# Products 2 and 4 summed in the PSUM banks of 1 and 3, ScalarE keeping copies; three sets of two banks, outer products two blocks late

### What is the reference?

```python
g = group_norm(x, 32 groups, eps=1e-5)            # x: (16, 56, 56, 256), float32, no scale or shift
t = 0.7 * mean(abs(W))                            # W: (3, 3, 256, 256)
ternary = sign(sign(W + t) + sign(W - t))
alpha = sum(abs(W) where abs(W) > t) / count(abs(W) > t)
y = conv2d(g, alpha * ternary, stride 1, 'SAME')  # NHWC, HWIO
out = x + relu(y + b)
```

### What was edited?

A block has one set of two banks, and there are three sets, used in turn. Products 3 and 1 open the banks (`open_banks`); ScalarE copies both into SBUF (`copy_m13`); products 4 and 2 are added on top (`add_inner`), so the banks then hold M3 + M4 and M1 + M2. ScalarE copies M3 + M4 as well (`copy_p`, new). VectorE gets the differences as 2 * copy - bank in one instruction and reads the sums from the bank and from the copy: one instruction of 784 elements less for each block. Seeds are written over the same banks, and outer products 0 and 5 are added there two blocks late instead of one. The order on TensorE is open_banks(k), outer(k - 2), add_inner(k); open_banks(k) waits until ScalarE has taken the outer rows of block k - 3. The order of the work on ScalarE and VectorE is changed too, for the first image and in the steady loop. The two matmuls with zeros that opened the outer banks, and their memset, are gone.

```diff
-B_M31, B_Y0, B_Y3, B_M2A, B_M4, B_M2B, B_STATS = 0, 2, 3, 4, 5, 6, 7
+
+SETS = 3
+B_STATS, B_IDLE = 2 * SETS, 2 * SETS + 1
...
+        def bank_1(k):
+
+            return 2 * (k % SETS)
...
             for k in range(SUM_DVE):
                 c, image, j = place_of(k)
                 slot = k % YSLOTS
-                pool.wait_ge(relu_made, k + 1)
+                if k:
+                    pool.wait_ge(rows_left, k + 1)
+                else:
+                    pool.wait_ge(relu_made, 1)
...
-            def sum_excess():
-                for k in range(KH):
-                    act.wait_ge(ter_made, KH)
+            def sum_excess(k):
+                act.wait_ge(ter_made, k + 1)
+                if k == KH - 1:
                     act.wait_ge(lo_out_made, HALVES)
-                    act.activation(w_over[k], w_abs[k], ACT.Relu, bias=neg_thr[:, :], accum_out=totals[:, k, 0:1]
-                                   ).then_inc(excess_made, 1)
-
-            def count_kept():
-                for k in range(KH):
-                    act.wait_ge(excess_made, k + 1)
-                    act.activation(w_over[k], w_over[k], ACT.Sign, accum_out=totals[:, k, 1:2]).then_inc(excess_made, 1)
+                act.activation(w_over[k], w_abs[k], ACT.Relu, bias=neg_thr[:, :], accum_out=totals[:, k, 0:1]
+                               ).then_inc(excess_made, 1)
+
+            def count_kept(k):
+                act.wait_ge(excess_made, KH)
+                act.activation(w_over[k], w_over[k], ACT.Sign, accum_out=totals[:, k, 1:2]).then_inc(count_made, 1)
...
-            def copy_m31(k):
+
+            def copy_m13(k):
+                first = bank_1(k)
                 act.wait_ge(m31_done, k + 1)
                 if k >= 2:
                     act.wait_ge(qd_made, k - 1)
                 else:
                     act.wait_ge(u_in_made, 3)
-                act.activation(M31[:, k % 2], PS[:, B_M31:B_M31 + 2, 0:NPOS], ACT.Copy
-                               ).then_inc(m31_copied, 1)
+                act.activation(M13[:, k % 2], PS[:, first:first + 2, 0:NPOS], ACT.Copy).then_inc(m31_copied, 1)
+
+
+            def copy_p(k):
+                act.wait_ge(m4_done, k + 1)
+                if k >= 2:
+                    act.wait_ge(seeds_made, k - 1)
+                act.activation(P34[:, k % 2], PS[:, bank_1(k) + 1, 0:NPOS], ACT.Copy).then_inc(p_copied, 1)
...
+            def outer_banks(k):
+                return PS[:, bank_1(k):bank_1(k) + 2, 0:NPOS]
+
+            def relu_outer(k):
+                act.wait_ge(m05_done, k + 1)
+                c = k % 2
+                ins = act.activation(Y[:, k % YSLOTS, 0:TILE:TILE - 1], outer_banks(k), ACT.Relu,
+                                     bias=bias[:, c:c + 1], scale=alpha[:, :])
+                ins.then_inc(outer_relu_made if k >= SUM_DVE else rows_left, 1)
...
-            signs(0)
+            for k in range(KH):
+                signs(k)
             deviation(0)
-            signs(1)
-            signs(2)
+            sum_excess(0)
             high_first()
             sum_and_mean(2)
             sum_and_mean(3)
-            copy_m31(0)
+            copy_m13(0)
+            sum_excess(1)
             channel_squares(2)
+            copy_m13(1)
+            sum_excess(2)
+            copy_p(0)
+            channel_squares(3)
+            copy_p(1)
             group_mean(1)
-            channel_squares(3)
+            edges(2)
             spreads(1)
-            copy_m31(1)
-            sum_excess()
+            count_kept(0)
+            copy_m13(2)
             deviation(1)
-            edges(2)
-            keep_rows()
             high_inner(2)
             outer_scale(1)
-            copy_m31(2)
-            count_kept()
             high_outer(2)
+            keep_rows()
+            count_kept(1)
+            count_kept(2)
+            copy_m13(3)
+            copy_p(2)
             act.wait_ge(b_loaded, 16)
             act.wait_ge(alpha_step, 3)
             relu_first()
+            high_inner(3)
+            relu_inner(1)
+            relu_outer(1)
+            edges(3)
+            copy_p(3)
             sum_and_mean(4)
-            relu_inner(1)
             channel_squares(4)
-
-            for u in range(3, UNITS):
-                ahead = u + 2
+            sum_and_mean(5)
+            relu_inner(2)
+            copy_m13(4)
+            high_outer(3)
+            group_mean(2)
+
+            for u in range(4, UNITS):
                 even = u % 2 == 0
+                relu_outer(2 * u - 6)
+                copy_p(2 * u - 4)
+                relu_inner(2 * u - 5)
+                if u + 1 < UNITS:
+                    channel_squares(u + 1)
                 if even:
+                    spreads(u // 2)
+                    copy_m13(2 * u - 3)
                     deviation(u // 2)
-                relu_outer(2 * u - 5)
-                if even:
                     edges(u)
+                    relu_outer(2 * u - 5)
                     high_inner(u)
                     outer_scale(u // 2)
+                    copy_p(2 * u - 3)
+                    high_outer(u)
+                    relu_inner(2 * u - 4)
+                    copy_m13(2 * u - 2)
+                    if u + 2 < UNITS:
+                        sum_and_mean(u + 2)
                 else:
+                    copy_m13(2 * u - 3)
                     high_inner(u)
+                    relu_outer(2 * u - 5)
+                    relu_inner(2 * u - 4)
                     edges(u)
-                relu_inner(2 * u - 4)
-                copy_m31(2 * u - 3)
-                if ahead < UNITS:
-                    sum_and_mean(ahead)
-                if even:
+                    copy_p(2 * u - 3)
+                    if u + 2 < UNITS:
+                        sum_and_mean(u + 2)
                     high_outer(u)
-                    relu_outer(2 * u - 4)
-                    if ahead < UNITS:
-                        channel_squares(ahead)
-                else:
-                    if ahead < UNITS:
-                        channel_squares(ahead)
-                    relu_outer(2 * u - 4)
-                    high_outer(u)
-                relu_inner(2 * u - 3)
-                if not even and ahead < UNITS:
-                    group_mean(ahead // 2)
-                copy_m31(2 * u - 2)
-                if not even and ahead < UNITS:
-                    spreads(ahead // 2)
+                    copy_m13(2 * u - 2)
+                    if u + 2 < UNITS:
+                        group_mean((u + 2) // 2)
             for k in range(2 * UNITS - 4, BLOCKS):
-                relu_outer(k - 1)
-                relu_inner(k)
+                relu_outer(k - 2)
+                relu_inner(k - 1)
+                copy_p(k)
                 if k + 1 < BLOCKS:
-                    copy_m31(k + 1)
+                    copy_m13(k + 1)
+            relu_outer(SUM_DVE)
+            relu_inner(BLOCKS - 1)
...
-                slot = k % YSLOTS
-                m31 = M31[:, k % 2]
-                first = min(B_M4, m2_bank(k))
-                m42 = PS[:, first:first + 2, 0:NPOS]
-                at3 = place3(k)
-                p, s, q, d = PS_sum[:, at3], PS_sum[:, 1 - at3], QD[:, at3], QD[:, 1 - at3]
-
-                dve.wait_ge(m31_copied, k + 1)
-                dve.wait_ge(m24_done, k + 1)
+                slot, first = k % YSLOTS, bank_1(k)
+                sums_12, sums = PS[:, first, 0:NPOS], PS[:, first:first + 2, 0:NPOS]
+                p, d, q = P34[:, k % 2], QD[:, 0], QD[:, 1]
+
+                dve.wait_ge(m2_done, k + 1)
+                dve.wait_ge(p_copied, k + 1)
                 if k:
                     dve.wait_ge(seeds_made, k)
-                dve.tensor_tensor(PS_sum[:, :, :], m31, m42, ALU.add).then_inc(ps_made, 1)
+                dve.scalar_tensor_tensor(QD[:, :, :], M13[:, k % 2], 2.0, sums,
+                                         ALU.mult, ALU.subtract).then_inc(qd_made, 1)
                 if image is not None:
-                    scale_step(image, 2)
-                dve.tensor_tensor(QD[:, :, :], m31, m42, ALU.subtract).then_inc(qd_made, 1)
-                if image is not None:
-                    scale_step(image, 3)
+                    scale_step(image, 0)
                 if k >= YSLOTS:
                     dve.wait_ge(stored[slot], 16 * (k // YSLOTS))
-                dve.wait_ge(ps_made, k + 1)
-                dve.tensor_tensor(Y[:, slot, 2], s, p, ALU.subtract)
+                dve.tensor_tensor(Y[:, slot, 2], sums_12, p, ALU.subtract).then_inc(y2_made, 1)
+                if image is not None:
+                    scale_step(image, 1)
                 dve.wait_ge(qd_made, k + 1)
                 dve.scalar_tensor_tensor(Y[:, slot, 1], q, -0.5, d,
                                          ALU.mult, ALU.add).then_inc(y12_made, 1)
-                y0, y3 = B_Y0, B_Y3
-                if k == BLOCKS - 1:
-                    y0, y3 = B_M31, B_M31 + 1
```

(187 more changed lines are left out.)

### Where does the old version spend its time?

How to read it: one execution, slowest core, us unless ns; L and a number is a source line. 1 busy time by engine, 2 the same in 40 slices (tenths; PEclk the granted TensorE clock), 3 DMA queues, 4 the chain that set the end, 5 groups by cost and what they waited for, 6 DMA issues and landing times.

```text
span 811.8 us, 11769 instructions
## 1 busy us (share of the span) xinstructions
PE 772.5 (95%) x4706; PEld 458.8 (57%) x4706; DVE 766.4 (94%) x862; ACT 558.4 (69%) x647; POOL 55.5 (7%) x72
## 2 busy tenths in 40 slices
PE   0299999999999999999999999999999999999998
PEld 0155555556555555655555565555656555565554
DVE  7999999999999999999999999999999999999734
ACT  6899976676787666668866666876666687664312
POOL 0000000000000000000000000000000000000000
PEclk9999999999999999999999999999999999999999
DMA  6423886887867677778767778776776777555465
GB/s 275 158 81 104 224 233 155 213 224 205 232 184 227 162 219 202 205 207 223 216 172 194 210 208 234 187 221 168 194 214 208 211 216 215 153 124 141 134 147 171
DMA packets 24087, 155.66 MB, mean 192 GB/s; under 512 B 2784, under 2 KB 3296, under 8 KB 20064
## 3 DMA queue, kind: packets, MB, share of 16 engines
q1 hardware_dynamic: 15104, 105.13, 34.4%
q0 software_dynamic: 8928, 49.78, 34.0%
HBM read 103.52 MB, written 51.38 MB: 191 GB/s over the span
## 4 chain that ended last, share of the span: by engine, by line
PE 91%; ACT 0%; DVE 0%; issue 0%
PE PS L935 90%; PE PS L908 1%; ACT Y L352 0%; ACT Y L487 0%; DVE Y L901 0%
## 5 line engine op out<-in xcount | busy, mean ns | idle before, releaser
L935 PE MATMUL PS<-Z,filt 128*128 128x392 f16 (+1 forms) x4608 | 762.4, 327 | 0.0
L935 PEld LDWEIGHTS PS<-Z,filt 128*128 128x128 f16 x4608 | 447.3, 98 | 306.9 <-issue 1.7
L493 ACT ACTIVATE Y<-PS,bias,alpha 128x784 f32<-128x784 f32 x62 | 61.9, 999 | 149.1 <-PE PS L935 149.1
L729 DVE SCALAR_TENSOR_TENSOR Z<-U,scale,Z 128x3136 f16<-128x3136 f32 (+1 forms) x34 | 109.9, 3239 | 4.2 <-ACT Z L429 4.1
L322 POOL DMA_DIRECT2D Y<-x x62 | 53.8, 867 | 738.2 <-ACT Y L493 652.4
L429 ACT ACTIVATE Z<-U,scale 128x3136 f16<-128x3136 f32 (+1 forms) x34 | 91.9, 2711 | 14.2 <-DVE scale L653 8.3
L382 ACT ACTIVATE unread<-X,neg_mean 128x3136 f32<-128x3136 f32 x32 | 92.9, 2904 | 0.5
L364 ACT ACTIVATE X<-X 128x3136 f32<-128x3136 f32 x30 | 84.2, 2806 | 0.0
L760 DVE TENSOR_TENSOR PS_sum<-M,PS 128x784 f32<-128x784 f32 x64 | 61.6, 963 | 20.2 <-PE PS L935 20.1
L477 ACT ACTIVATE Y<-Y,bias,alpha 128x784 f32<-128x784 f32 x63 | 64.8, 1029 | 0.5 <-DVE Y L771 0.5
L763 DVE TENSOR_TENSOR QD<-M,PS 128x784 f32<-128x784 f32 x64 | 61.6, 962 | 0.0
(11 more groups left out here) (103 smaller groups left out, 367.8 us busy)
## 6 DMA issues: line engine op xcount, KB each, us to landing
X<-x SPq DMA_DIRECT2D x31, 1568.0 KB, 7.1
Y<-x POOLq DMA_DIRECT2D x62, 784.0 KB, 7.2
out<-Y SPq DMA_DIRECT2D x62, 784.0 KB, 3.3
Z<-w SPq DMA_DIRECT2D x3, 768.0 KB, 11.4
X<-x SPq DMA_DIRECT2D x2, 784.0 KB, 4.9
out<-Y SPq DMA_DIRECT2D x3, 392.0 KB, 2.6
out<-Y SPq DMA_DIRECT2D x2, 196.0 KB, 2.3
bias<-b SPq DMA_DIRECT2D x1, 1.0 KB, 12.4
```

Of the source, the lines that this page charges most:

```text
L493: ins = act.activation(Y[:, k % YSLOTS, 0:TILE:TILE - 1], PS[:, B_Y0:B_Y3 + 1, 0:NPOS], ACT.Relu, bias=bias[:, c:c + 1], scale=alpha[:, :])
L729: dve.scalar_tensor_tensor(z_rows(slot, 1, h, places), source, factor[:, u // 2 % 2, h:h + 1], z_rows(slot, 0, h, places), ALU.mult, ALU.s ...
L935: ins = pe.matmul(PS[:, bank, at:at + e - a], filt[:, i, kw, half, c * P:(c + 1) * P], Z[:, slot, part, half, PLACE[i], a:e], start=fresh ...
```

### How fast was the old version?

| | before |
|---|---|
| time, median of 3 (range) | 813.45 us (813.16 to 813.65) |
| the profiled execution: its time, its span | 813.53 us, 811.8 us |
| granted TensorE clock, mean of the span | 0.998 of full speed |
| TensorE matmul (PE) busy | 772.5 us, 95% of the span |
| VectorE (DVE) busy | 766.4 us, 94% |
| ScalarE (ACT) busy | 558.4 us, 69% |
| GpSimd (POOL) busy | 55.5 us, 7% |
| DMA | 155.66 MB, mean 192 GB/s |

### What was expected?

The prediction took TensorE to bound the kernel: new waits of 15.3 us in the first images, less the old wait of 1.4 us, gave +13.9 us, so 827 us, range 818 to 832 us.

### What happened to the run time?

The edit cost 1.4% of the run time.

| | before | after |
|---|---|---|
| time, median (range) | 813.52 us (813.16 to 813.65, 4 runs) | 824.71 us (822.11 to 826.39, 4 runs) |
| ratio to before | | 1.0136, 95% interval 1.0109 to 1.0162 |
| span of the profiled execution | 811.8 us | 822.8 us |
| VectorE busy | 766.4 us | 712.1 us |
| ScalarE busy | 558.4 us | 591.6 us |

The change makes the kernel 1.4% slower. VectorE has 54 us less to do and ScalarE 33 us more, and neither number is the reason.

A forecast was written before the change was run, and what follows sets the result against it.

The forecast's parts named there:

- the seeds of block 0: First image: VectorE serves block 0 until 66 us, TensorE wants its seeds at 63.8 us; 2.5 us lost.
- the first bank set: First image: bank set 0 is freed only after ScalarE's high parts, at about 76 us; 1.9 us lost.
- The saving on VectorE: Middle of the kernel: the 0.96 us instruction taken from VectorE per block is off the path, as TensorE bounds.
- The steady loop: Blocks of 11.9 us: few new waits, as ScalarE's two urgent jobs each have 4 us, its longest instruction 2.9 us.
- Four waits at the start: First two images: TensorE waits in four places, 2.5, 1.9, 5.2 and 4.6 us.
- the ReLU of block 1 behind alpha: Opening block 4's banks: this ReLU comes at about 94 us, TensorE is there at 89 us; 5.2 us lost.
- ScalarE's sums of image 2: Ahead of image 2's mean and copy: two sums and one pass of squares make TensorE wait 4.6 us.
- small ones: Small further waits of TensorE around image 2, 1.1 us together.
- The mean "as before": First image: ScalarE gives the mean of image 1 at about 60 us, unchanged from the kernel before.
- the wait of VectorE: First image: VectorE needs the mean of image 1 before serving block 0, so it idles near 4 us.

### Why was the prediction right in its direction and place, and too high in its terms?

**Main cause.** The slowdown (813.5 to 824.7 us, ratio 1.0136) is made in the first two images: TensorE, which is the path of this kernel, waits 9.6 us there in four places where it waited 1.4 us in one, because VectorE and ScalarE, which work strictly in the order of the program, have the pieces it needs listed too late. Moving these pieces forward (serving block 0 ahead of the wait for the mean; alpha; the two ReLUs of block 1) with the new bank layout untouched brought the time to 817.9 us, so 6.8 of the 11.2 us go with that order. The two waits that these pieces caused, 1.36 us for the seeds of block 0 and 4.66 us for the banks of block 4, fell to none and to 0.54 us (with a new one of 0.44 us for the seeds of block 2); that much is shown. The other two, for the first bank set and for the means of image 2 (1.4 and 2.2 us), were still 1.0 and 3.0 us, and no run shows whether another order would end them.

**The saving on VectorE is worth nothing: right.** The prediction said that one instruction of 0.96 us less for each block lies off the path, as PE was busy for all of the 680 us in the middle. VectorE's busy time fell from 766 to 712 us, and an image takes TensorE 47.52 us in both kernels.

**The steady loop keeps its pace: right.** The prediction counted two urgent jobs of ScalarE for each block, each with about 4 us of room against an instruction of at most 2.9 us. From 113 us on the products stand still nowhere.

**Four waits at the start: right places, sizes too large.** The prediction had 2.5, 1.9, 5.2 and 4.6 us for the seeds of block 0, the first bank set, the ReLU of block 1 behind alpha, and ScalarE's sums of image 2, and 1.1 us for small ones behind them. The trace has 1.4, 1.4, 4.7, 2.2 and none: 9.6 us against 15.3. The count began too late: ScalarE gave the mean of image 1 at 58.9 us and not at 60, so VectorE stood still for 3.0 us instead of 4, and the end of that chain, the ReLU that frees block 4's banks, came at 91.3 instead of 94 us; TensorE stood there at 86.7 instead of 89, so that wait was short by only 0.5 us. The term that missed by most is the last, 4.6 us counted and 2.2 measured. A late start can't explain it, as both sides of that wait run from the same ReLU: ScalarE took 10.0 us from it to the means, and TensorE 7.7 us for the 36 matmuls between, at the lower clock. With the clock held up they took 6.1 us and the wait was 4.0. So 1.7 of the 2.4 us missing from this wait had turned into slow matmuls, and only the rest was counted too high.

**The mean "as before": a misreading.** The prediction took the 60 us from a row in which VectorE uses the mean of image 1; it did not wait for it there. ScalarE had that mean at 52.2 us in the kernel before and at 58.9 in the kernel after, whose list puts two sums over the weights, three copies out of PSUM and one more pass of squares ahead of it. VectorE wanted it at 56.1 us. So the figure was near by luck, and the wait of VectorE, which the prediction laid to serving block 0 behind the mean, hangs as well on how late ScalarE's new order gives the mean. That order was not tried the other way.

The Trainium skill, "PSUM — Partial Sum Buffer", section "Engine vs sequencer instructions", calls the queues of ScalarE and VectorE strict FIFO. The trace agrees: ScalarE stood still for 5.2 us ahead of the first block's ReLU, waiting for alpha, though the high part of unit 3, listed behind it, had the rows of U for its first half at 82.4 us, 2.4 us before that ReLU began.

**Left out of the sum: the clock.** After the 4.7 us wait the granted clock was 0.54 for 3.6 us, so mostly at the 1.2 GHz level of the two, and 36 matmuls took 7.7 us instead of 6.1; behind the wait for the means 60 took 11.7 instead of 10.0. With the waits filled by 61 matmuls whose results nothing reads the granted clock stayed at 1.00 and the kernel took 822.3 us, 2.4 us less, of which 1.7 us are the clock. Part of the loss is not new: the kernel before has a stretch at 0.90 behind its own wait of 1.4 us, and 108 matmuls take 19.8 us there, 1.9 us more than the 17.9 us due. The Trainium skill, "TensorE: Matmul & The Clock Gate", section "What's actually happening", says that TensorE's clock is gated to half when the engine has been idle and comes back under sustained work; the 0.54 behind the longest wait agrees, and so does the 1.00 with the waits filled.

**Left out of the sum: the last stores.** The outer rows come two blocks late, so the store of block 61 comes later and the inner rows of block 62, behind it in SyncE's order, are stored among the last ones. From TensorE's end to the end of the execution it is 5.0 us instead of 3.6. In the kernel with the idle matmuls this part was 4.3 us, and putting the early-finished store ahead of the waiting one took it back to 3.6 us and the time from 822.34 to 821.77 us. So 0.6 to 0.7 of the 1.4 us are shown to be this order; why the part is 5.0 us without idle matmuls and 4.3 with them stays open.

**The sum as measured.** Waits 9.6 - 1.4 = +8.2 us; lower clock 3.4 us against 1.9 before, +1.5 us; the part behind TensorE +1.4 us; start of the products 42.97 instead of 43.71 us, -0.7 us. The last is an accident of the one execution: in the six other runs, none of which changes that stretch, the products start between 43.11 and 44.08 us. That is +10.4 us, and the spans differ by 11.0 us; 0.6 us is in none of the terms. The forecast of 827 us had +13.9 us from waits alone. Waits forecast 5.7 us too long, and 2.9 us of two costs not forecast, partly cancelled, so that the number is nearer than its terms, and that is luck.

**What stays open.** With serving block 0, alpha and the ReLUs of block 1 moved forward, 817.9 us is still 4.5 us above the kernel before: waits of 5.0 us against 1.4, of which 3.0 us are for the means of image 2, and an end behind TensorE that is 1.6 us longer. ScalarE is busy for 26.3 of the 29 us from 86 to 115 us in the kernel after (22.1 of 29 before), so the wait for the means may be a matter of how much it has to do there, and not of order alone. That was not tried.

### What carries over to other kernels?

Where one engine bounds the steady state, work taken from another engine is worth nothing there, but a longer pipeline is paid for at both ends: list what the bound engine needs in the first rounds, follow each need back through the in-order queues that feed it, and put the work that waits for something late (a mean, a scalar) behind the work that is ready. Read the end as well: a step that comes a block later also brings its stores together at the very end. A wait of the bound engine has to be counted with the clock behind it, and a gain ahead of a fixed event only lengthens the wait for it.

### What did the runs show of the hardware that was not expected?

- Waits of like length were not followed by like clocks: behind a wait of 1.38 us the kernel before had 0.90 from 75 to 86 us, while the kernel after, with waits of 1.36 and 1.38 us in the same part, had 1.00 from 60 to 86 us.
- Idle matmuls in the waits did not only win 2.4 us; the time was steadier with them too, 822.28 to 822.72 us and, run again, 822.13 to 822.48 us, instead of 822.11 to 826.39 us.
- The last two stores, of 196 KB each, landed in 2.3 us (median) where two other stores had been issued in the 3.5 us ahead of them, and in 2.4 us with three; with four it was 3.0 and 3.1 us in the kernel with idle matmuls and 3.5 us in the kernel after.
